# Layer 2's weight products and its root, in another order around the end of the second expert mixture

**Profile.** One profiled execution on the slowest core, in us unless ns is written; L12 is line 12 of the kernel. 1 busy time (PEld: TensorE's weight loads), 2 busy tenths in 40 slices (PEclk: granted clock), 3 DMA queues, 4 the chain that ended last, 5 costly groups with the idle time before them and its releaser, 6 DMA issues.

```text
span 2346.9 us, 43037 instructions
## 1 busy us (share of the span) xinstructions
PE 2115.3 (90%) x14158; PEld 1755.2 (75%) x14158; DVE 1877.0 (80%) x3850; ACT 1352.4 (58%) x3408; POOL 1305.0 (56%) x1970
## 2 busy tenths in 40 slices
PE   5969999699999988999997899998899999569997
PEld 2348888589888877888887788886788888336665
DVE  5865687689999989999998677776587887777887
ACT  2213354688888877888885433332345545677665
POOL 4913343288999988999996211110344444654443
PEclk9979999799999999999999899999799999888999
DMA  4211121310000020000000401001000000001110
GB/s 135 83 39 60 49 86 54 126 35 15 15 17 15 24 82 18 17 15 19 17 6 2 130 21 28 21 21 59 8 8 8 8 6 2 1 21 50 33 31 19
DMA packets 39930, 82.34 MB, mean 35 GB/s; under 512 B 6048, under 2 KB 25824, under 8 KB 35776
## 3 DMA queue, kind: packets, MB, share of 16 engines
q1 hardware_dynamic: 39712, 79.60, 10.3%
HBM read 67.00 MB, written 12.58 MB: 34 GB/s over the span
## 4 chain that ended last, share of the span: by engine, by line
PE 59%; DVE 17%; POOL 11%; issue 7%; ACT 5%; DMA 0%; DVEq 0%; ACTq 0%; POOLq 0%; SPq 0%
PE bank L896 6%; PE bank L499 6%; PE bank L1519 5%; PE bank L309 4%; PE bank L1534 4%; PE bank L1556 3%; PE bank L912 3%; PE bank L1543 3%; PE bank L518 3%; PE bank L1525 2%; POOL l_tiny L1834 2%; PE bank L1567 2%; PE bank L2008 2%; PE bank L1575 2%; POOL l_cat L1883 2%
## 5 line engine op out<-in xcount | busy, mean ns | idle before, releaser
L1519 PE MATMUL bank<-l_wr,l_xq 128*128 128x256 f32 (+1 forms) x1024 | 214.4, 352 | 17.4 <-ACT l_xq L1665 14.0
L896 PE MATMUL bank<-m_xr,m_wgr 128*128 128x512 f32 x864 | 211.9, 394 | 1.6 <-DVE m_xr L1015 1.6
L1519 PEld LDWEIGHTS bank<-l_wr,l_xq 128*128 128x128 f32 x1024 | 159.5, 193 | 35.7 <-issue 18.7
L896 PEld LDWEIGHTS bank<-m_xr,m_wgr 128*128 128x128 f32 x864 | 159.2, 190 | 32.5 <-issue 2.2
L1834 POOL TENSOR_TENSOR l_tiny<-l_tiny,l_minus_half 128x6 f32<-128x6 f32 x128 | 175.1, 1368 | 10.7
L1637 ACT ACTIVATE xn_T<-bank,l_head_b,l_head_w 128x512 f32<-128x512 f32 x128 | 99.7, 779 | 127.9 <-PE bank L1567 127.9
L1556 PE MATMUL bank<-l_wpr,l_cat 128*128 128x256 f32 x1024 | 168.7, 308 | 1.9 <-POOL l_cat L1883 1.9
L814 POOL TENSOR_TENSOR m_wgr<-m_wg,m_wgr 128x512 fp32r<-128x512 f32 x18 | 23.3, 1295 | 263.1 <-ACT m_wgr L803 263.1
L1222 POOL TENSOR_SCALAR l_stage<-l_stage,l_means,l_full_scale 128x128 f32<-128x128 f32 x80 | 69.5, 881 | 160.0 <-DVE l_means L1209 160.0
L1534 PE MATMUL bank<-xn_T 128*128 128x128 f32 x1024 | 140.3, 280 | 18.7 <-ACT xn_T L1609 17.3
L2716 ACT ACTIVATE l_pr<-bank,l_negmax 128x256 f32<-128x256 f32 x256 | 118.0, 474 | 66.1 <-DVE l_negmax L2748 66.1
(11 more groups left out here) (375 smaller groups left out, 6351.3 us busy)
## 6 DMA issues: line engine op xcount, KB each, us to landing
l_stage<-in_l_w SPq DMA_DIRECT2D x8, 1024.0 KB, 4.8
l_xs<-l_saved SPq DMA_DIRECT2D x25, 256.0 KB, 2.6
l_centred<-l_stage SPq DMA_DIRECT2D x6, 1024.0 KB, 4.1
l_stage<-l_centred SPq DMA_DIRECT2D x6, 1024.0 KB, 4.7
m_unsplit<-in_m_w SPq DMA_DIRECT2D x14, 384.0 KB, 3.2
m_wg<-in_m_gu SPq DMA_DIRECT2D x18, 256.0 KB, 2.7
x_norm<-in_ctxT_b SPq DMA_DIRECT2D x32, 128.0 KB, 2.0
l_stage<-in_l_wp SPq DMA_DIRECT2D x4, 1024.0 KB, 4.9
```

Of the source, the lines that this page charges most:

```text
L896: r = e.matmul(banks[2 * (n % 2) + half][:, :], WGR[:, u % 2, a, k, half, :], XR[:, b, k, cols], start=k == 0 and m == 0, stop=k == KT - 1 ...
L1519: r = e.matmul(to, XQ[:, q % 2, v, k, :], WR[:, j, part, k, h0 * P:h1 * P], start=k == 0 and part == 0, stop=k == KT - 1 and part == 1)
```

**Starting point.**

| what | value |
|---|---|
| time, median of 3 runs | 2351.04 us (2348.51 to 2352.15) |
| the profiled execution: its time, its span | 2348.68 us, 2346.9 us |
| TensorE matmul (PE) busy | 2115.3 us (90%) |
| VectorE (DVE) busy | 1877.0 us (80%) |
| ScalarE (ACT) busy | 1352.4 us (58%) |
| mean granted TensorE clock | 0.959 of full speed |
| chain that ended last, by engine | PE 59%, DVE 17%, POOL 11%, issue 7%, ACT 5% |
| products of absorbed values (L1933) start to end | 1629.30 to 1635.55 us |
| products of absorbed queries (L1938) start to end | 1635.48 to 1638.41 us |

**Computes.**

```python
x = x + jnp.tanh(g_ffn[1]) * _L1_ffn_ref(_layernorm(x, axis=-1), ...)        # second mixture of experts
x = x + jnp.tanh(g_xattn[2]) * _L2_xattn_ref(_layernorm(x, axis=-1), ctx_2048, itok, ...)

# inside _L2_xattn_ref: 16 heads of 128, latents of 64 (keys, values) and 96 (queries)
kv_c = kv @ W_kvc
q_c = q @ W_dq
q_nope = (q_c @ W_uq).reshape(b, lq, H, HD)
k_nope = (kv_c @ W_uk).reshape(b, lk, H, HD)
v = (kv_c @ W_uv).reshape(b, lk, H, HD)
...
out = attn @ v
return out @ W_o
```

**Patch.** TensorE does the absorbed queries' products first, without waiting for the end of the mixture beyond its own order; then it waits for the mixture's last addition (not for the statistics) and does the absorbed values' products. ScalarE's copies of the absorbed values move from a stage ahead of the layer norm into the layer norm, behind the root and ahead of the copies to `XT`. The load of the root's table, the first instruction of that stage, thereby stands ahead of the wait for the mixture's end and of those copies. VectorE's copy of the absorbed queries waits for the first signal instead of the fifth.

```diff
-            moe_ends = ends
+            moe_ends, moe_added = ends, ends[1]
...
             def absorb_tensor(e):
-                begin(e, moe_ends)
                 e.wait_ge(*loaded(n_loaded))
+                for h in range(H):
+                    r = e.matmul(banks[2 + h // 8][0:QC, (h % 8) * C:(h % 8 + 1) * C], wuqT[:, h, :], wukT[:, h, :],
+                                 start=True, stop=True)
+                r.then_inc(absorbed.sem, 1)
+                e.wait_ge(*moe_added)
                 for h in range(H):
...
-                for h in range(H):
-                    r = e.matmul(banks[2 + h // 8][0:QC, (h % 8) * C:(h % 8 + 1) * C], wuqT[:, h, :], wukT[:, h, :],
-                                 start=True, stop=True)
-                r.then_inc(absorbed.sem, 1)
-
-            def absorb_scalar(e):
-                begin(e, moe_ends)
+
+            def keep_values(e):
                 for n in range(4):
-                    e.wait_ge(*absorbed(n + 1))
+                    e.wait_ge(*absorbed(n + 2))
                     e.copy(VO[:, 2 * n:2 * n + 2, :].rearrange("p a d -> p (a d)"), banks[4 + n][:, :]).then_inc(put.sem, 1)
 
             def absorb_vector(e):
                 e.tensor_copy(seg[:, :], seg_i[:, :]).then_inc(segf.sem, 1)
-                e.wait_ge(*absorbed(5))
+                e.wait_ge(*absorbed(1))
...
-            stage(tensor=absorb_tensor, scalar=absorb_scalar)
-            ends = layernorm(ends, ring=2) + [loaded(n_loaded), put(4), put_q(1), segf(1)]
+            stage(tensor=absorb_tensor)
+            ends = layernorm(ends, ring=2, between=keep_values) + [loaded(n_loaded), put(4), put_q(1), segf(1)]
             stage(vector=absorb_vector)
```

**After the run.** Run time stayed within half a per cent, down by 0.26%.

| what | before | after |
|---|---|---|
| time, median of 22 runs each (us) | 2349.76 (2346.64 to 2352.15) | 2340.65 (2337.42 to 2351.38) |
| ratio after to before | | 0.9974, 95% interval 0.9963 to 0.9985 |
| the profiled execution: time, span (us) | 2348.68, 2346.9 | 2337.42, 2335.6 |
| mean granted TensorE clock | 0.959 | 0.964 |

On average the kernel became faster, by 0.26%. Its times lie in two groups: 13 executions from 2337.4 to 2342.1 us (mean 2339.2) and 9 from 2348.8 to 2351.4 us (mean 2349.6); the median falls into the first, while the ratio, a gain of 6.1 us, is the average over both. The nine are no faster than the kernel before, whose mean is also 2349.6 us. The mean granted TensorE clock of each execution is known: 0.962 to 0.966 in the 13, and in the nine 0.960 except one with 0.962. The trace is of the first group; its span is 11.3 us shorter than that of before.

A forecast was written before the change was run, and what follows sets the result against it. TensorE's idle time and the transposes' wait were taken to bound this place: 3.87 + 1.13 us less a hand-over gives 4.9, less 0.2 about 4.7 (2346.3); with the clock 5.2, so 2345.8 us, range 2343.2 to 2349.0.

The forecast's parts named there:

- The term for idle time and wait: At the mixture's end: TensorE's 3.87 us idle and 1.13 us wait behind the products vanish; transposes start 4.9 us earlier.
- The products' duration: Both product sets behind the mixture: 9.11 us with the clock as mixed as before, 6.55 at full, 13.1 at half.
- a gain from the clock was counted for the products alone: Products behind the mixture: full clock throughout gives a gain of 7 us, half 1; a little over 4.7 likelier, 5.2.
- The feared slower way: Attention's first steps: shifted burst leaves some four more at half clock, about 2.5 us each, ending near 2356; slower 0.04.

**Why the prediction was right in its direction, and what it missed.**

The forecast was 2345.8 us after 2351.04, a gain of 5.2. The change gave 0.9974 (0.9963 to 0.9985) of the time before, on average 6.1 us less, and by medians 2340.65 instead of 2349.76 us, 9.1 less; the traced execution was 11.3 shorter. Direction and place were as forecast, and in that trace nothing was lost later (in another one 1.7 of 10.9 us were). That the forecast gain came near the average one is luck: 13 executions were 10.3 us faster than before by the mean, nine not at all, and none took between 2342.2 and 2348.7 us.

**The main cause.** The change gains in two ways, in the trace of about equal size: TensorE loses an idle gap and a wait, and it has its full clock for more of the next 50 us (between 1624 and 1690 us the mean granted clock was 0.87 instead of 0.69). Of the 11.2 us won in the trace by the attention's first output projection, 3.87 are the idle gap ahead of the products and 1.13 the wait for the root behind them, together 5.0. The rest is clock: the products took 7.67 instead of 9.11 us (1.4), the way from first transpose to first attention product 8.7 instead of 10.2 us (1.5), and the attention's first 35.6 us became 32.6 (3.0); 0.3 us is what the two executions differ in at the mixture's end. That the clock by itself is worth this much, and that work in TensorE's idle time brings it, was shown in the old order: with the idle time there filled by products that nobody reads, the kernel took 2342.1 us beside 2349.91, a gain of 7.8 us, and its trace has the same mean clock of 0.87 between 1624 and 1690 us. The share of the clock isn't the same in every execution: three more traces of the changed kernel give it 5.7 us, another one, whose products were mostly at half clock, 2.2. The 5.0 us of order are read from the timeline; no run changes the order at an unchanged clock.

**The term for idle time and wait (3.87 + 1.13 us) was right.** Both are gone from the timeline, and the root, done at 1631.01 instead of 1637.82 us, is no longer the last wait: the first transpose stands directly behind the products.

**The products' duration was mis-sized.** The forecast kept the 9.11 us of before, and allowed 6.55 at full and 13.1 at half clock. Measured were 7.67 us in one execution and 11.2 in another, at mean clocks of 0.83 and, for the two sets, 0.50 and 0.61. The bounds held; the old mean clock in the sum was off by 1.4 us one way and by about 2 the other.

**The step that failed: a gain from the clock was counted for the products alone.** The forecast took the duration of the transposes and of the attention's start over unchanged, saw the clock behind the products only as a way to lose, and set the best gain at 7 us. Yet the trace before has half clock from 1641.2 to 1668.7, behind the place of the change, with TensorE busy for 23.73 of these 27.50 us. The half-clock stretch shrank to 13.6 us, and 4.5 us were won in the transposes and the attention's start. A kernel in which only ScalarE's root was put ahead of its copies, with the products in their old order, shows it best: the first transpose came only 1.4 us earlier, the first output projection 7.0 us, and the kernel took 2343.3 us beside 2350.4.

**The feared slower way, some four attention steps more at half clock, did not happen in the traces of the changed kernel.** Its price of 2.5 us a step names no rows. Its kind did happen elsewhere: with TensorE's products moved, but ScalarE's copies left ahead of the root, one execution stayed at half clock in layer 3 until 2153 us and took 2355.5 us, while others of the same kernel took as little as 2338.4.

**What stays open.** Nine of the first 22 executions took 2348.8 to 2351.4 us, as long as before, and none of them left a trace; in 7 later executions this did not come back (2340.1 to 2343.6 us). Their mean granted clock, 0.960 for eight of them, is that of the kernel before and lower than the 0.962 to 0.966 of the 13 others, so the difference looks like clock; but a traced execution with 0.961 took 2340.1 us, so the mean alone doesn't decide, and it doesn't say where the clock was lost. A long half-clock stretch in layer 3, as in the execution of 2355.5 us, would cost about as much; that it is the reason here was not shown. Different chips are not needed for such a spread: the ten executions with TensorE's products moved, all on one chip, spread over 17 us. Nor was it shown why the clock rises early in one execution and late in the next of the same kernel.

**What to carry to other kernels.**

Where a change closes an idle gap of TensorE, look in the windows at the granted clock of the stretch behind the gap, not only at the gap: here, in the trace, the work behind it gave back nearly as much (4.5 us) as the gap and the wait themselves (5.0). Before reordering, fill the gap with products that nobody reads; it is a cheap way to see what the clock alone is worth. And when times of one kernel spread over 10 us, one trace tells what happened in one execution, not what the change is worth.

**What the hardware showed.**

With TensorE's products moved, but ScalarE's copies left ahead of the root, one execution had TensorE busy for 43.00 of 43.00 us in layer 3 (2110 to 2153) with the granted clock at 0.50 all the while. In the changed kernel's trace the same stage was back at full clock by 2119.6, after some 16 us of unbroken work.

The Trainium skill, on the page "TensorE: Matmul & The Clock Gate", section "Part 1: The HAM clock gate (the "warmup" mystery)", says that "the default state is throttled, and activity releases the throttle". The kernel in its old order with TensorE's idle time filled agrees with that: it ran the same products and transposes at 1.00 that were at 0.71 and 0.60 before. The 43 us do not, and there the measurement decides: activity did not release the throttle within them.

The transposes used TensorE for 5.46 of 8.60 us and still ran at 1.00 after the change, while before, with 6.52 busy of 8.50 us, they ran at 0.51. At half clock the same products also keep TensorE busy for longer, so the busy share of a stretch by itself did not tell its clock.

The load of ScalarE's table for the root took 1.28 us, before the change as after it, and cost nothing once it stood ahead of a wait: ScalarE was idle there anyway, from 1622.12 to 1630.79 us.
